# A graph-attention and layer-norm kernel: the weighted sum taken a row tile at a time, from turned weights as the stationary operand

## The diff under test

`weigh` becomes the form of `last_weigh` for every batch: for one tile t it keeps the four 128x128 blocks of `pT_sb` stationary and streams the four 128x128 blocks of `x_sb`, so the rows come out as rows. `oT_ps`, `oT_sb`, `copy_oT` and `turn_back` go. `o_ps` is now two banks used by turns. The orders of all queues around them are new: tile 0 is weighed between two transposes of the same batch, tiles 1 to 3 at the end of the stage; `residual` moves to the front of VectorE's stage; and GpSimd takes the split of the scores' operand (`rest`) ahead of the root.

```diff
-            def weigh(b):
-                pe.wait_ge(pT_ready, NT * b + NT)
-                if b >= 1:
-                    pe.wait_ge(oT_ready, b)
+            def weigh(b, t):
+                if b >= 3 and t == 0:
+                    pe.wait_ge(x_in[b % XBUF], 16 * (b // XBUF) + 16)
+                pe.wait_ge(pT_ready, NT * b + t + 1)
+                if t == 0 and b == 0:
+                    pe.wait_ge(c_ready, 2)
+                elif t == 0 and b >= 2:
+                    pe.wait_ge(y_added, NT * (b - 1))
+                to = last_o(t) if b == LAST else o_ps[b % 2][:, t, :]
                 for c in range(NT):
-                    last = nc.tensor.matmul(oT_ps[:], x_sb[b % XBUF][:, c, :], pT_sb[b % 2][:, c, :, :],
-                                            start=(c == 0), stop=(c == NT - 1))
-                last.then_inc(oT_done, 1)
-
-            def turn_back(b):
-                pe.wait_ge(oT_ready, b + 1)
-                if b >= 1:
-                    pe.wait_ge(y_added, NT * b)
-                for t in range(NT):
-                    last = nc.tensor.transpose(o_ps[:, t, :], oT_sb[b % 2][:, t, :], ident[:])
-                last.then_inc(o_done, 1)
...
+                    last = nc.tensor.matmul(to, pT_sb[b % 2][:, c, t, :], x_sb[b % XBUF][:, c, :],
                                             start=(c == 0), stop=(c == NT - 1))
                 last.then_inc(o_done, 1)
...
-            for b in range(LAST):
+            for b in range(1, LAST):
                 transpose_p(b, 0)
                 score(b + 1, 0)
-                if b == 0:
-                    transpose_x(2)
-                else:
-                    turn_back(b - 1)
                 transpose_p(b, 1)
                 score(b + 1, 1)
                 transpose_p(b, 2)
-                if b == 0:
-                    score(1, 2)
+                weigh(b, 0)
                 transpose_p(b, 3)
-                if b >= 1:
-                    score(b + 1, 2)
+                score(b + 1, 2)
                 score(b + 1, 3)
-                weigh(b)
+                weigh(b, 1)
+                weigh(b, 2)
+                weigh(b, 3)
...
             for b in range(2, LAST):
                 copy_pT(b, 0)
                 exponents(b, 3)
                 copy_pT(b, 1)
                 lift(b + 1, 0)
                 copy_pT(b, 2)
+                lift(b + 1, 1)
                 copy_pT(b, 3)
-                lift(b + 1, 1)
                 exponents(b + 1, 0)
-                lift(b + 1, 2)
                 if b + 3 < B:
                     high(b + 3)
+                lift(b + 1, 2)
                 lift(b + 1, 3)
                 exponents(b + 1, 1)
                 exponents(b + 1, 2)
-                copy_oT(b)
...
+            for b in range(1, LAST):
+                if b >= 2 and b + 3 < B:
+                    turn_x(b + 3)
+                residual(b - 1, 0, 2)
                 add_adj(b + 1, 0)
-                residual(b - 1, 0, 1)
-                invert_sums(b)
-                residual(b - 1, 1, 3)
+                residual(b - 1, 2, 3)
                 add_adj(b + 1, 1)
                 add_up(b + 1, 0)
+                if b == 1:
+                    turn_x(4)
+                row_stats(b - 1, 0, 1)
+                residual(b - 1, 3, 4)
+                add_up(b + 1, 1)
+                row_stats(b - 1, 1, 2)
                 add_adj(b + 1, 2)
-                if b + 3 < B:
-                    turn_x(b + 3)
+                row_stats(b - 1, 2, 3)
                 add_adj(b + 1, 3)
-                row_stats(b - 1, 0, 1)
-                add_up(b + 1, 1)
-                residual(b - 1, 3, 4)
+                row_stats(b - 1, 3, 4)
                 add_up(b + 1, 2)
-                row_stats(b - 1, 1, 4)
+                moments(b - 1)
                 add_up(b + 1, 3)
-                moments(b - 1)
+                invert_sums(b)
```

More of the change, by code:

```diff
@@ L116, in gnn_resnorm_kernel @@
         pT_sb = [sb(f"pT_sb{k}", [P, NT, NT, P], f32) for k in range(2)]
-        oT_sb = [sb(f"oT_sb{k}", [P, NT, P], f32) for k in range(2)]
         low_all = sb("low_all", [P, B * NT], f32)
@@ L145, in gnn_resnorm_kernel @@
         pT_ps = [bank(f"pT_ps{k}", [P, NT, P]) for k in range(2)]
-        oT_ps = bank("oT_ps", [P, NT, P])
-        o_ps = bank("o_ps", [P, NT, P])
+        o_ps = [bank(f"o_ps{k}", [P, NT, P]) for k in range(2)]
         def score_bank(b, t):
-            return oT_ps[:].rearrange("p t q -> p (t q)") if (b, t) == (0, 3) else ring[(NT * b + t) % RING][:]
+            return o_ps[1][:].rearrange("p t q -> p (t q)") if (b, t) == (0, 3) else ring[(NT * b + t) % RING][:]
         def first_xT(t):
-            return oT_ps[:, t, :] if t < 2 else pT_ps[0][:, t, :]
+            return o_ps[1][:, t, :] if t < 2 else pT_ps[0][:, t, :]
         def last_o(t):
@@ L160, in g_o @@
         def g_o(t):
-            return (oT_ps, xT_ps)[t % 2][:, 0, :]
+            return (o_ps[1], xT_ps)[t % 2][:, 0, :]
         def g_bank(t):
-            return ring[t][:] if t < RING else o_ps[:].rearrange("p t q -> p (t q)")
+            return ring[t][:] if t < RING else o_ps[0][:].rearrange("p t q -> p (t q)")
         w_in = sem("w_in")
@@ L213, in gnn_resnorm_kernel @@
         pT_ready = sem("pT_ready")
-        oT_done = sem("oT_done")
-        oT_ready = sem("oT_ready")
         o_done = sem("o_done")
@@ L385, in signed, with variance @@
                                         ALU.mult, ALU.mult).then_inc(signed_ready, 1)
-            def root_of_variance(b):
+            def variance(b):
                 k = b % 2
@@ L391, in root_of_variance, with root @@
                 nc.gpsimd.tensor_scalar(neg_mean[k][:], mean_var[k][:, :, 0], -1.0, None, ALU.mult).then_inc(var_ready, 1)
+            def root(b):
+                k = b % 2
                 pool.wait_ge(var_ready, 2 * b + 2)
@@ L410, in _ @@
                     signed(2)
+                if b >= 2:
+                    variance(b - 2)
                 if b + 3 < B:
                     rooted_xT(b + 3)
+                    rest(b + 3)
                 if b >= 2:
-                    root_of_variance(b - 2)
+                    root(b - 2)
                     normal(b - 2)
                 if b + 3 < B:
-                    rest(b + 3)
                     signed(b + 3)
-            root_of_variance(LAST - 1)
+            variance(LAST - 1)
+            root(LAST - 1)
             k = (LAST - 1) % 2
@@ L491, in transpose_p @@
                 last.then_inc(pT_done, 1)
-            def weigh(b):
-                pe.wait_ge(pT_ready, NT * b + NT)
-                if b >= 1:
-                    pe.wait_ge(oT_ready, b)
-                for c in range(NT):
-                    last = nc.tensor.matmul(oT_ps[:], x_sb[b % XBUF][:, c, :], pT_sb[b % 2][:, c, :, :],
-                                            start=(c == 0), stop=(c == NT - 1))
-                last.then_inc(oT_done, 1)
-            def turn_back(b):
-                pe.wait_ge(oT_ready, b + 1)
-                if b >= 1:
-                    pe.wait_ge(y_added, NT * b)
-                for t in range(NT):
-                    last = nc.tensor.transpose(o_ps[:, t, :], oT_sb[b % 2][:, t, :], ident[:])
-                last.then_inc(o_done, 1)
[L510 to L514, removed]
+            def weigh(b, t):
[7 more added lines that the diff above has]
+                to = last_o(t) if b == LAST else o_ps[b % 2][:, t, :]
+                for c in range(NT):
+                    last = nc.tensor.matmul(to, pT_sb[b % 2][:, c, t, :], x_sb[b % XBUF][:, c, :],
                                             start=(c == 0), stop=(c == NT - 1))
@@ L523, in _ @@
             pe.wait_ge(a_in, 16)
-            nc.tensor.transpose(o_ps[:, 0, 0:R], a_rows[:], ident[0:R, 0:R]).then_inc(a_done, 1)
+            nc.tensor.transpose(o_ps[0][:, 0, 0:R], a_rows[:], ident[0:R, 0:R]).then_inc(a_done, 1)
             nc.tensor.matmul(pT_ps[1][:, 0, :], blank[:], blank[:], start=True, stop=True).then_inc(warm, 1)
@@ L531, in _ @@
             pe.wait_ge(c_step, 3)
-            nc.tensor.transpose(o_ps[:, 1, 0:R], c_wide[:], ident[0:R, 0:R]).then_inc(c_done, 1)
+            nc.tensor.transpose(o_ps[0][:, 1, 0:R], c_wide[:], ident[0:R, 0:R]).then_inc(c_done, 1)
             transpose_x(1)
@@ L536, in _ @@
             score(0, 3)
-            for b in range(LAST):
+            transpose_p(0, 0)
+            score(1, 0)
+            transpose_x(2)
+            transpose_p(0, 1)
+            score(1, 1)
+            transpose_p(0, 2)
+            weigh(0, 0)
+            transpose_p(0, 3)
+            score(1, 2)
+            score(1, 3)
+            weigh(0, 1)
+            weigh(0, 2)
+            weigh(0, 3)
+            for b in range(1, LAST):
                 transpose_p(b, 0)
                 score(b + 1, 0)
-                if b == 0:
-                    transpose_x(2)
-                else:
-                    turn_back(b - 1)
```

(80 more changed lines are left out.)

## What the kernel has to compute

```python
def _L0_gnn_ref(hidden, adj, A_interval, a_rel, t_rel, time_w):
    e_struct = jnp.einsum('bid,bjd,rd->bijr', hidden, hidden, a_rel)
    tenc = jax.lax.stop_gradient(jnp.cos(A_interval[..., None] * time_w))
    e_time = jnp.einsum('bijt,rt->bijr', tenc, t_rel)
    e = jax.nn.leaky_relu(e_struct + e_time, negative_slope=0.2)
    idx = jnp.clip(adj - 1, 0, 4)[..., None]
    sel = jnp.take_along_axis(e, idx, axis=-1)[..., 0]
    alpha = jnp.where((adj >= 1) & (adj <= 5), sel, NEG)
    alpha = jax.nn.softmax(alpha, axis=-1)
    return jnp.einsum('bij,bjd->bid', alpha, hidden)
x = _layernorm(x + _L0_gnn_ref(x, adj, adj, a_rel, t_rel, time_w), axis=-1)
```

## Baseline

| what | before |
|---|---|
| time, median of 3 executions (lowest to highest) | 154.59 us (154.58 to 155.76) |
| the profiled execution: its time / its span | 154.33 us / 152.5 us |
| granted TensorE clock, mean of the span | 0.994 |
| TensorE (PE) busy, share of the span | 144.2 us, 95% |
| ScalarE (ACT) busy | 138.4 us, 91% |
| VectorE (DVE) busy | 132.4 us, 87% |
| GpSimd (POOL) busy | 91.9 us, 60% |
| share of the chain that ended last which is PE | 86% |

### One profiled run, no edit

How to read it: one execution, slowest core, us unless ns; L and a number is a source line. 1 busy time by engine, 2 the same in 40 slices (tenths; PEclk the granted TensorE clock), 3 DMA queues, 4 the chain that set the end, 5 groups by cost and what they waited for, 6 DMA issues and landing times.

```text
span 152.5 us, 2880 instructions
## 1 busy us (share of the span) xinstructions
PE 144.2 (95%) x682; PEld 97.4 (64%) x682; DVE 132.4 (87%) x458; ACT 138.4 (91%) x297; POOL 91.9 (60%) x156
## 2 busy tenths in 40 slices
PE   5998999999999999999999999999999999999960
PEld 4745557485766758485857667584857667584950
DVE  5479799979999999989999999989999999899691
ACT  3679999999999999999999999999999999999750
POOL 2100062924959597795949596885949498577073
PEclk9999999999999999999999999999999999999997
DMA  5999999999698949597988959494970102202205
GB/s 137 260 368 157 302 203 269 357 363 258 187 264 289 245 148 285 111 336 106 338 132 279 207 186 265 142 301 101 346 110 21 48 0 73 69 0 71 69 0 148
DMA packets 52913, 28.79 MB, mean 189 GB/s; under 512 B 28313, under 2 KB 44702, under 8 KB 52894
## 3 DMA queue, kind: packets, MB, share of 16 engines
q1 hardware_dynamic: 52864, 28.58, 72.0%
q10 hardware_dynamic: 30, 0.01, 0.0%
HBM read 24.38 MB, written 4.19 MB: 187 GB/s over the span
## 4 chain that ended last, share of the span: by engine, by line
PE 86%; DVE 4%; ACT 3%; DMA 2%; issue 1%; POOL 1%; ACTq 0%
PE oT_ps L498 34%; PE pT_ps L490 17%; PE ring L481 9%; PE ring L482 8%; PE ring L483 8%; PE o_ps L507 4%; PE ring L477 3%; DMA a_rows<-in_L_gnn_a_rel_dram 2%; ACT p_sb L643 1%; DVE y_sb L913 1%; ACT near_sb L636 1%; DVE y_sb L886 1%; PE xT_ps L459 1%; ACT pT_sb L651 1%; POOL y_sb L426 1%
## 5 line engine op out<-in xcount | busy, mean ns | idle before, releaser
L498 PE MATMUL oT_ps<-pT_sb,x_sb 128*128 128x512 f32 x120 | 54.0, 593 | 0.0
L643 ACT ACTIVATE p_sb<-e_sb,low_all 128x512 f32<-128x512 f32 x64 | 46.9, 736 | 0.4 <-DVE low_all L856 0.3
L845 DVE SCALAR_TENSOR_TENSOR near_sb<-adj_sb,ring 128x512 f32<-128x512 int32 x56 | 37.7, 678 | 9.5 <-issue 6.1
L856 DVE CUSTOM_DVE_ANT_0 e_sb<-ring,near_sb 128x512 f32<-128x512 f32 x63 | 42.6, 679 | 0.2
L651 ACT COPY pT_sb<-pT_ps 128x512 f32<-128x512 f32 x64 | 36.1, 591 | 3.1 <-PE pT_ps L490 2.5
L490 PEld LDWEIGHTS pT_ps<-ident,p_sb 128*128 128x128 f32 x256 | 30.3, 141 | 13.0 <-issue 7.9
L636 ACT ACTIVATE ring<-ring,c_lift 128x512 f32<-128x512 f32 x56 | 37.3, 674 | 0.3 <-DVE near_sb L845 0.3
L498 PEld LDWEIGHTS oT_ps<-pT_sb,x_sb 128*128 128x128 f32 x120 | 22.6, 189 | 23.5 <-issue 21.6
L490 PE MATMUL pT_ps<-ident,p_sb 128*128 128x128 f32 x256 | 36.2, 273 | 1.0 <-ACT p_sb L643 0.8
L481 PE MATMUL ring<-halves 128*128 128x512 f32 x56 | 26.7, 478 | 0.0
L399 POOL TENSOR_SCALAR y_sb<-y_sb,neg_mean,rstd 128x128 f32<-128x128 f32 x56 | 24.3, 446 | 1.6
(11 more groups left out here) (109 smaller groups left out, 142.7 us busy)
## 6 DMA issues: line engine op xcount, KB each, us to landing
adj_sb<-in_adj_dram SPq DMA_DIRECT2D x15, 1024.0 KB, 5.7
x_sb<-in_x_dram SPq DMA_DIRECT2D x16, 256.0 KB, 5.4
out_dram<-y_sb SPq DMA_DIRECT2D x15, 256.0 KB, 3.2
x_blk<-in_x_dram SPq DMA_DIRECT2D x52, 64.0 KB, 5.4
adj_sb<-in_adj_dram SPq DMA_DIRECT2D x4, 256.0 KB, 5.8
out_dram<-y_sb SPq DMA_DIRECT2D x2, 128.0 KB, 2.1
w_rows<-in_L_gnn_time_w_dram ACTq DMA_DIRECT2D x1, 1.2 KB
a_rows<-in_L_gnn_a_rel_dram ACTq DMA_DIRECT2D x1, 2.5 KB
```

Of the source, the lines that this page charges most:

```text
L498: last = nc.tensor.matmul(oT_ps[:], x_sb[b % XBUF][:, c, :], pT_sb[b % 2][:, c, :, :], start=(c == 0), stop=(c == NT - 1))
L643: nc.scalar.activation(p_sb[k][:, t, :, :].rearrange("p c q -> p (c q)"), e_sb[k][:, t, :], ACT.Exp, bias=low_all[:, at:at + 1], scale=-1. ...
L845: nc.vector.scalar_tensor_tensor(near, adj_sb[b % ADJBUF][:, t, :], -1.0, term, ALU.add, ALU.add).then_inc(adj_added, 1)
L856: nc.vector.tensor_tensor_reduce(out=e_sb[k][:, t, :], in0=score_bank(b, t), in1=near_sb[at % NEARBUF][:], scale=-SLOPE * BIG, scalar=3.0e ...
```

## Expected

TensorE alone was taken to bound the steady stages; 15 x 0.44 - 15 x 0.17 = 4.05 us, counted as 3.9 us for weaker first batches, gave 154.59 - 3.9 = 150.7 us, range 149.5 to 152.7 us.

## Measured

Change in run time: -3.4%.

The changed kernel takes 149.75 us (median of 4 executions, 148.96 to 150.2) where the kernel before takes 154.86 us beside it. The ratio is 0.9655, with a 95% interval of 0.9596 to 0.9714: faster by about 3.4%. The profiled execution took 150.2 us with a span of 148.4 us; before it was 154.33 us with a span of 152.5 us.

A forecast was written before the change was run, and what follows sets the result against it.

The forecast's parts named there:

- the saving that was counted: TensorE's path per batch: 3.87 us removed, four row-form tiles at 3.60 us added, so the stage shrinks by 0.27 us.
- in the steady stages TensorE alone sets the pace: Steady stages: waits run only through TensorE, busy all 8.49 us of a batch; VectorE is busy 7.84, ScalarE 8.33 us.
- The terms of the sum: Per batch on TensorE: turned product 3.43 and turn back 0.44 us go, four tiles add 3.60 us; stage 8.22 us.
- The new orders: Other engines' queues in the steady stage: they should follow TensorE's 8.22 us, unless the new order makes VectorE wait.
- The thin margin on VectorE: Steady stage: VectorE keeps 7.84 us, leaving under 0.4 us for waits on scores or the lift; more loses part of the gain.
- ScalarE's copy: Steady stage: ScalarE loses its copy of the turned product, over 0.4 us, and comes to under 7.9 of 8.22 us.
- Slower matmuls in the stage: Steady stage: tiles cost 0.99 us each, four 3.96 us, 0.09 us over what goes; about 156 us; slower by over 1%: 0.04.
- Head and tail: Last batch: only the turn back ahead of it goes, 0.44 us; first two batches may give less, so 3.9 us, not 4.05.

## Afterwards

### Why the prediction was right on the time and wrong on what set the stage

The main cause of the measured outcome: in the kernel before a loop of waits held a batch's stage at 8.49 us, with TensorE's own work, about 8.40 us, close behind it, and the change shortened both. The loop runs through a score, VectorE's work in queue order until it frees a score bank, the last score of the stage, which needs that bank, the whole weighing (the weighted sum's matmuls) behind it, and the next stage's first turn and score. The row form cut TensorE's own work to 8.09 us. Weighing one of the four tiles before the last score, which the row form allows, took 0.89 us out of the loop. The number that shows it: with the row form but all four tiles at the end of the stage, the kernel took 155.62 us, slower than before (154.65 us beside it), with a stage of 8.54 us. With that one tile moved and nothing else, it took 150.01 us, with a stage of 8.09 us.

Point by point:

- **The time.** 150.7 us was forecast, in 149.5 to 152.7 us, and 149.75 us measured. The direction was right, and the size nearly. That it came out so was in part luck: the saving that was counted, TensorE's shorter work, gains nothing by itself, as the form with all four tiles at the end of the stage took 155.62 us. It became time only because the change also moves a tile, which the forecast did not count on.
- **The step that failed: "in the steady stages TensorE alone sets the pace".** It was read from a chain of waits that ran through TensorE alone and a TensorE busy 8.49 of 8.49 us. Neither shows how long the next limit is. A wait of 0.1 us on VectorE in each stage of the kernel before was the sign of it: TensorE's weight load for the last score sat idle 0.25 us, until VectorE had written the row's extreme that frees the bank. Less work on TensorE alone gains little: with the turned product kept and the turn back and its copy dropped, 0.44 us of TensorE's work less in a stage, the kernel took 153.66 us, and the stage went from 8.49 to 8.42 us.
- **The terms of the sum.** The turned product and turn back, 3.87 us together, were sized right. Four row tiles were put at 3.60 us and cost 3.57 us. The stage was forecast at 8.22 us and came to 8.09 us: 0.03 us from that term, and 0.10 us from the wait on VectorE, which was counted as TensorE's work.
- **The new orders** were judged as something the other engines could follow, and not as what the gain depends on. One of them is that: the same form in the old orders gave nothing, and the new place of one tile in TensorE's order gave what the times show. With that place and the old orders of VectorE, ScalarE and GpSimd the kernel took 150.01 us, so those other orders brought nothing beyond it that can be told from noise.
- **The thin margin on VectorE** was named, and a wait came, but of another kind. The turn of x's blocks, moved to the head of VectorE's stage, waited 2.41 us for a DMA once, near 40 us, and 1.67 us of it reached TensorE. With the turn put back in the middle of VectorE's stage that wait was gone, but ScalarE then waited 0.96 us for the turned blocks in each stage, which became 8.76 us, and the kernel took 155.45 us. With ScalarE's new order the place at the head is the cheaper of the two.
- **ScalarE's copy.** The forecast put ScalarE under 7.9 us in a stage once the copy of the turned product is gone, and it came to 7.89 us. Its going gained next to nothing: the kernel before without it took 154.36 us (ratio 0.9977, 0.9948 to 1.0005), and the changed kernel with a like copy added kept its stage of 8.09 us in eight of ten rounds and took 8.18 and 8.19 us in the other two. There ScalarE had no idle time left, so a copy more is where ScalarE begins to set the stage.
- **Slower matmuls in the stage** than in the last batch, the forecast's way to a slower kernel, did not come: a tile costs 0.89 us, in the stage as at the end.
- **Head and tail.** The turn back before the last batch's weighing was counted as 0.44 us gained at the end. What follows the last full weighing was 11.54 us before and 11.50 us after. The head, up to the end of batch 1's weighing, gained 0.62 us. The 13 stages between gained 3.44 us: the shorter stage would give 13 times 8.49 - 8.09 = 0.40 us, 5.2 us, and the wait of 1.67 us for the DMA takes away nearly all of the difference.

What stays open: the new orders with the old form have no run. That they could gain at most the 0.10 us of the wait, as TensorE's own work there is about 8.40 us, is argued from the trace and not shown. That the turn back made the difference between a loop of 8.49 us and one of 8.42 us is read from the traces too. Nor does a run show which of the other new orders gives the gain of the head, where the kernel with only the one tile moved is later (batch 1's last tiles start at 29.16 us against 27.02 us); it has no wait for the DMA, and its span is 148.5 us against 148.4 us.

### What to carry to other kernels

An engine that is busy all the time and stands alone on the chain of waits does not promise that work taken off it is gained: before counting work taken off it, follow the loop through the other engines' queues, from an operation to the buffer it frees and back, and add its length. Here a wait of 0.1 us that came back in every stage marked such a loop. Work that stands between the freeing of a buffer and the next round lies in the loop; a form that splits into parts lets one part be moved in front of the wait, and that can be worth more than the cycles that the form saves.

### What the runs showed of the hardware that was not expected

- Short float32 passes of 128 columns, each with its own weight load, run at 0.112 us each back to back (24 in 2.68 us), the whole 512-column product at 0.43 us for each pass (8 in 3.43 us): the row form, with four times as many loads, costs only 4% more of TensorE's time. The loads' records of 0.19 us each overlap.
- The record of a ScalarE instruction grew where the engine had no idle time, and its cost did not. The copy of the turned weights shows 0.59 us in the changed kernel and 0.75 to 0.78 us in the one with a copy added, and in both the next instruction starts 0.47 to 0.52 us after it. In that kernel 8.09 us busy in a stage of 8.09 us meant an engine that was falling behind, by up to 0.09 us a stage.
